# Transposed rows kept for the second layer, the root later, and the rates a step ahead

## The chip, the core and the metric

The kernel runs on one core of a Trainium2 chip. The metric is the device time in microseconds. Three runs of the kernel before took 3211.46 to 3213.27 us, with a median of 3212.13 us. PE is TensorE (PEld its weight loads), DVE is VectorE, ACT is ScalarE, POOL is GpSimd, SP is SyncE, whose queue issues all DMAs of the loops.

## The reference

Two graph layers over 8192 nodes with 128 channels and a dense 8192 x 8192 matrix `adj` of float32. Each layer is a residual around a layer norm and a relu:

```python
h = relu(layernorm(x))
msg = h @ W + B                                   # layer 1
sens = exp(-(1.0 / adj - 1.0) ** 2 / (2 * 0.25))
x = x + where(adj < 1.0, sens, 0.0) @ msg

h = relu(layernorm(x))                            # layer 2
h = relu(adj @ h @ gcn_w + gcn_b)
h = (h - mean) * rsqrt(var + eps) * ln_g + ln_b
xz = h @ w_in;  xc, z = split(xz)                 # 256 channels each
u = silu(causal_conv4(xc));  dbc = u @ w_xp       # 8 + 16 + 16 columns
dt = softplus(dbc[:, :8] @ w_dt + b_dt)
state = exp(dt * A) * state + dt * B * u          # along the 8192 nodes, 16 states
y = (state @ C + u * D_skip) * silu(z)
x = x + y @ w_out
```

## The kernel before

Both layers walk over `adj` in 16 groups `g` of 512 rows, and in each group over 16 tiles `k` of 512 columns, 1 MB each. A tile comes by DMA into one of four slots (`adj_slot`), with 128 rows by 4 on the partitions. For the product with the messages it has to lie the other way round, so TensorE transposes it, sixteen 128x128 blocks a tile, into PSUM (line 458 in layer 1, line 1115 in layer 2).

**Layer 1.** For one tile: VectorE zeroes what is 1 or more, in place in the slot (`mask`, line 337). TensorE transposes it into two halves of 1024 columns of PSUM. ScalarE takes the logarithm of each half into one of eight `edge` buffers (line 269), later `exp(-x)` in place, which is the reciprocal r (line 275). VectorE makes (r - 2) r of it (`exponent`, line 343), and ScalarE the weight `exp(-2 x - 2)` (`weigh`, line 261). TensorE multiplies it with the messages seven tiles later (line 470), into the accumulator `acc`. The code of each engine is a loop over groups with 16 unrolled steps; in step k ScalarE does logarithm k, weight k - 2, reciprocal k, and VectorE does mask k and exponent k - 2.

A group's end stands inside the next group's steps: `take_y` copies `acc` to `yt` at step 8 (line 349), TensorE turns it, `add_x` adds the residual (line 356) and takes the statistics, VectorE does the variance, ScalarE the square root by Ln and Exp (`group_root`, lines 244 and 246) at step 11, VectorE a Newton step, the norm (line 380) and the relu into `h2` (line 384). POOL does nothing in the loop of layer 1. The next group's first product waits for `yt`, since `acc` is one bank. SyncE stores the new rows of x to `out` at step 14.

**Layer 2** runs three groups at a time, each in another phase, in the same 16 steps. For group g the *product*: 16 transposes, four evictions by ScalarE (line 964) into the two `whole` buffers, and four products (line 1129; each shows as two matmul records). For group g - 1 the *prep*: the product with `gcn_w`, the norm, four products with `w_in`, the convolution on VectorE, u (line 1022), its product with `w_xp` (line 1164), the gate `sz` (line 1027), two products for dt, and the softplus, whose last part on VectorE begins at line 1032 in step 14. For group g - 2 the *items*, one of the 16 states in each step: ScalarE makes the rates `da` = exp(dt A) (`rates`, line 948), VectorE the scan over 512 nodes (line 1063), the input of the next scan (`feed`, line 1052) and the product with C (line 1072), and POOL adds that to y (line 785). Group 0 has a product alone and group 1 no items; the last groups have no product and no prep. SyncE loads the `adj` tiles again, and the rows of B and C broadcast from HBM.

The order is written out by hand and held by semaphores. Layer 2's loop holds two groups in one round.

## Time and profile before

| | us |
|---|---|
| median of three runs | 3212.13 |
| the profiled execution, its own time | 3214.94 |
| its span, first to last instruction | 3213.2 |
| TensorE busy | 3048.8 (95%) |
| VectorE busy | 2725.7 (85%) |
| ScalarE busy | 2566.1 (80%) |
| POOL busy | 794.6 (25%) |
| mean granted clock of TensorE | 0.973 |

The page's slices of the span (40 of them, busy share in tenths, granted clock in tenths of full speed):

```profile
PE   4999999999999999999999999999999999999865
DVE  7988888888888888881049999999999999999987
ACT  5899999999999999994467777777777677677642
POOL 3400000000000000000014444544444444444454
PEclk7999999999999999999999999999999999999988
DMA  7566666666666666664667767777777677777522
```

Layer 1 fills the first 18 slices: ScalarE at 9, VectorE at 8, POOL idle after the first two. Layer 2's first two groups are the next four slices, with VectorE and POOL low, and then all three phases run together. A busy share is a mean over such stretches. In what follows a "stretch" is always given by its times from the span's start. Idle time of an engine that no other waits for costs nothing.

### The profile page before, as it was taken

Reading aid. Unit: us, or ns where it says so; the run is one execution under the profiler, and the core shown is the slowest. Engines: PE = TensorE matmul, PEld = TensorE weight load, DVE = VectorE, ACT = ScalarE, POOL = GpSimd, SP = SyncE. Lnnn points to the kernel's source line nnn. Section 1 sums busy time; section 2 is a strip of 40 time slices with the busy share of each in tenths; the row PEclk is TensorE's granted clock in tenths of the full one; section 3 lists DMA queues with packets and bytes.
Section 4 is the critical chain, followed back from the end, with each engine's and each line's share of the span. In section 5 each row is a group of like instructions: output and inputs, shape, how many; then the busy total and the mean of one; then the engine's idle time right before and its main releaser. Section 6 shows DMA issues by size and latency. Waiting matters only on the chain.

```text
span 3213.2 us, 42526 instructions
## 1 busy us (share of the span) xinstructions
PE 3048.8 (95%) x13504; PEld 1825.2 (57%) x13504; DVE 2725.7 (85%) x2408; ACT 2566.1 (80%) x3084; POOL 794.6 (25%) x600
## 2 busy tenths in 40 slices
PE   4999999999999999999999999999999999999865
PEld 4665555555565555555655555555556555565422
DVE  7988888888888888881049999999999999999987
ACT  5899999999999999994467777777777677677642
POOL 3400000000000000000014444544444444444454
PEclk7999999999999999999999999999999999999988
DMA  7566666666666666664667767777777677777522
GB/s 223 161 203 195 197 198 191 196 192 202 202 202 192 200 198 194 193 198 147 184 220 277 273 243 257 276 272 256 257 253 278 244 270 270 252 252 266 207 88 86
DMA packets 329555, 696.21 MB, mean 217 GB/s; under 512 B 13865, under 2 KB 48178, under 8 KB 313010
## 3 DMA queue, kind: packets, MB, share of 16 engines
q1 hardware_dynamic: 329394, 694.28, 66.4%
q8 instruction: 75, 1.23, 0.2%
q14 instruction: 86, 0.70, 0.1%
HBM read 684.79 MB, written 9.44 MB: 216 GB/s over the span
## 4 chain that ended last, share of the span: by engine, by line
PE 34%; issue 29%; ACT 16%; POOL 12%; DVE 6%; SPq 1%; DMA 1%; ACTq 0%; POOLq 0%; DVEq 0%
PE ps_layer L470 14%; POOL y L785 10%; PE ps_layer L1129 7%; ACT edge L275 7%; ACT edge L269 7%; PE ps_layer L458 6%; PE ps_layer L1115 4%; DVE hs L1063 2%; ACT edge L261 1%; DVE adj_slot L337 1%; POOL whole L796 1%; PE ps_layer L1172 1%; DMA adj_slot<-in_adj_dram 1%; PE ps_layer L1164 1%; ACT whole L964 1%
## 5 line engine op out<-in xcount | busy, mean ns | idle before, releaser
L470 PE MATMUL ps_layer<-edge,msg 128*128 128x512 f32 x2048 | 939.8, 603 | 34.7 <-DVE yt L349 33.3
L1129 PE MATMUL ps_layer<-whole,h 128*128 128x512 f32 x2048 | 971.4, 597 | 0.0
L964 ACT ACTIVATE whole<-ps_layer 128x512 f32<-128x512 f32 x1024 | 555.2, 594 | 457.1 <-PE ps_layer L1115 455.9
L343 DVE SCALAR_TENSOR_TENSOR edge<-edge 128x2048 f32<-128x2048 f32 x256 | 598.2, 2337 | 155.9 <-ACT edge L275 155.7
L785 POOL TENSOR_TENSOR y<-y,hc 128x1024 f32<-128x1024 f32 x224 | 528.1, 2357 | 746.0 <-DVE hc L1072 745.7
L1063 DVE TENSOR_TENSOR_SCAN hs<-da,state,ps_layer 128x512 f32<-128x512 f32 x512 | 626.3, 1265 | 60.0 <-ACT da L948 50.4
L1115 PEld LDWEIGHTS ps_layer<-ident,adj_slot 128*128 128x128 f32 x4096 | 478.0, 141 | 269.3 <-issue 254.3
L470 PEld LDWEIGHTS ps_layer<-edge,msg 128*128 128x128 f32 x2048 | 376.2, 193 | 420.3 <-issue 418.8
L337 DVE SCALAR_TENSOR_TENSOR adj_slot<-adj_slot 128x2048 f32<-128x2048 f32 x256 | 590.4, 2306 | 17.5 <-DMA adj_slot<-in_adj_dram 16.3
L458 PEld LDWEIGHTS ps_layer<-ident,adj_slot 128*128 128x128 f32 x4096 | 467.4, 143 | 176.0 <-issue 85.3
L1115 PE MATMUL ps_layer<-ident,adj_slot 128*128 128x128 f32 x4096 | 538.8, 275 | 8.1 <-issue 7.7
L269 ACT ACTIVATE edge<-ps_layer 128x1024 f32<-128x1024 f32 x512 | 513.3, 1092 | 40.2 <-PE ps_layer L458 39.3
L458 PE MATMUL ps_layer<-ident,adj_slot 128*128 128x128 f32 x4096 | 505.9, 278 | 38.0 <-DVE adj_slot L337 37.9
L261 ACT ACTIVATE edge<-edge 128x2048 f32<-128x2048 f32 x256 | 510.1, 1993 | 3.4 <-DVE edge L343 3.4
L275 ACT ACTIVATE edge<-edge 128x2048 f32<-128x2048 f32 x256 | 509.0, 1988 | 0.1
L1129 PEld LDWEIGHTS ps_layer<-whole,h 128*128 128x128 f32 x2048 | 352.5, 192 | 251.2 <-issue 158.3
L948 ACT ACTIVATE da<-dt,a_sb 128x512 f32<-128x512 f32 x512 | 341.5, 722 | 59.6 <-DVE hs L1063 51.2
L805 POOL MEMSET state<- 128x32 f32 x1 | 0.1, 124 | 1373.0 <-DVE h L384 1373.0
L1052 DVE TENSOR_TENSOR ps_layer<-ps_layer,bc_sb 128x1024 f32<-128x1024 f32 x256 | 315.5, 1233 | 16.9 <-DVE ps_layer L1043 2.3
L1072 DVE TENSOR_TENSOR hc<-hs,bc_sb 128x1024 f32<-128x1024 f32 x224 | 295.0, 1317 | 6.2 <-DVE conv L1008 6.2
L1183 PE MATMUL ps_layer<-whole,ident 128*128 128x512 f32 x128 | 83.8, 789 | 62.4 <-POOL whole L796 62.4
L987 DVE BATCH_NORM_STATS2 stats<-hn 128x6 f32<-128x128 f32 x64 | 13.8, 279 | 96.1 <-ACT hn L870 96.1
(94 smaller groups left out, 1448.8 us busy)
## 6 DMA issues: line engine op xcount, KB each, us to landing
adj_slot<-in_adj_dram SPq DMA_DIRECT2D x512, 1024.0 KB, 5.8
bc_sb<-bc_rows SPq DMA_DIRECT2D x128, 1024.0 KB, 6.6
x_both<-in_x_dram SPq DMA_DIRECT2D x16, 256.0 KB, 6.3
out_dram<-x_both SPq DMA_DIRECT2D x16, 256.0 KB, 6.2
og<-out_dram SPq DMA_DIRECT2D x16, 256.0 KB, 7.3
out_dram<-og SPq DMA_DIRECT2D x16, 256.0 KB, 12.0
bc_rows<-xp SPq DMA_DIRECT2D x16, 64.0 KB, 2.6
b_bc<-in_L_gnn_B_dram SPq DMA_DIRECT2D x1, 512.0 KB, 16.1
```

The costliest lines, as they stand in the source:

```text
L261: nc.scalar.activation(e, e, ACT.Exp, scale=-2.0, bias=-2.0).then_inc(edge_ready, 1)
L269: nc.scalar.activation(edge[:, k % EDGES, s * 2 * BANK:(s + 1) * 2 * BANK], turn_ps[:, s, :], ACT.Ln, bias=TINY).then_inc(ln_done, 1)
L275: nc.scalar.activation(e, e, ACT.Exp, scale=-1.0).then_inc(recip_done, 1)
L337: nc.vector.scalar_tensor_tensor(out=a, in0=a, scalar=1.0, in1=a, op0=ALU.is_lt, op1=ALU.mult).then_inc(masked, 1)
L343: nc.vector.scalar_tensor_tensor(out=e, in0=e, scalar=2.0, in1=e, op0=ALU.subtract, op1=ALU.mult).then_inc(expo_done, 1)
L458: ins = nc.tensor.transpose(turn_ps[:, s, b * GR + r * P:b * GR + (r + 1) * P], adj_slot[:, k % SLOTS, r, (2 * s + b) * P:(2 * s + b + 1) ...
L470: ins = nc.tensor.matmul(acc, msg[:, j, :], edge[:, k % EDGES, b * GR:(b + 1) * GR], start=(j == 0), stop=(j == N // P - 1))
L785: nc.gpsimd.tensor_tensor(v, v, hc[:, k % 2], ALU.add).then_inc(y_added, 1)
L964: nc.scalar.activation(whole[:, k % 2, b, :], bank(b % 2), ACT.Identity).then_inc(kept, 1)
L1063: nc.vector.tensor_tensor_scan(hs[:, b, h, :], da[:, b, h, :], dbu[:, h, :], state[:, k, h:h + 1], ALU.mult, ALU.add).then_inc(scanned, 1)
L1115: ins = nc.tensor.transpose(bank(b % 2)[:, r * P:(r + 1) * P], adj_slot[:, k % SLOTS, r, b * P:(b + 1) * P], ident[:, :])
L1129: ins = nc.tensor.matmul(acc, h2[:, j, :], whole[:, k % 2, b, :], start=first, stop=last)
```

## The change

Layer 1 already transposes each tile that layer 2 transposes again. The change keeps a quarter of them.

- **Kept tiles** (`raw`: k = 2, 6, 10, 14 of every group but group 0). In layer 1 such a tile isn't masked in its slot. TensorE transposes it as it is. Its first half goes to a third area of PSUM, which held messages in group 0 alone. VectorE copies both halves to one of two `stage` buffers, and SyncE stores that buffer to HBM (`rows_turned`). VectorE then masks from `stage` into `edge`, and ScalarE takes one logarithm of 2048 elements in place, after the weight of tile k - 2 and not ahead of it. In layer 2 slot 2, which these tiles always had, is loaded with the kept rows as they are. TensorE multiplies straight from the slot, with no transposes and no evictions.
- **VectorE in layer 1** does the exponent first in a step and then the mask of the next tile that isn't kept, one step earlier than before. `take_y` stands at step 7 and `add_x` at step 11.
- **A group's norm in layer 1** (variance, Newton, norm and relu) goes to POOL, and ScalarE's `group_root` from step 11 to step 15. A new semaphore lets `take_y` wait until POOL has read `yt`'s memory.
- **Rates in layer 2**: `da` has four buffers and not two. In step k ScalarE makes the rates of state k + 1, and those of the next group's state 0 at the end of step 15.

The core of the diff:

```diff
+KEEP = 4
+KEPT = 2
+def raw(g, k):
+    return k % KEEP == KEPT and not (isinstance(g, int) and g == 0)
...
+        def keep_raw(g, q):
+            n = RAWS * (g - 1) + q
+            sp.wait_ge(copied, 2 * n + 4)
+            sp.dma_start(rows_turned[g, q], stage[:, q % 2]).then_inc(raw_kept[q % 2], 16)
...
+        for g in range(G):
+            variance(g)
+            newton(g)
+            norm_group(g)
+            pool.wait_ge(h2_ready, g + 1)
+            pool.sem_inc(rows_free, 1)
...
         def logarithm(g, k):
             c = K * g + k
+            if raw(g, k):
+                act.wait_ge(raw_masked, raw_no(g, k) + 1)
+                e = edge[:, k % EDGES, :]
+                nc.scalar.activation(e, e, ACT.Ln, bias=TINY).then_inc(ln_done, 2)
+                return
...
             for k in range(K):
+                if raw(g, k):
+                    weigh(g, k - 2)
                 logarithm(g, k)
-                weigh(g, k - 2)
+                if not raw(g, k):
+                    weigh(g, k - 2)
                 reciprocal(g, k)
-                if k == LAG + 4:
+                if k == K - 1:
                     group_root(act, g - 1)
...
+        def mask_raw(g, k):
+            c, n = K * g + k, raw_no(g, k)
+            q = k // KEEP
+
+            dve.wait_ge(raw_kept[q % 2], 16 * (RAWS // 2 * (g - 1) + q // 2 + 1))
+            for s in range(2):
+                dve.wait_ge(turned, 2 * c + s + 1)
+                nc.vector.tensor_copy(stage[:, q % 2, s * 2 * BANK:(s + 1) * 2 * BANK], slot_of(g, k, s)
+                                      ).then_inc(copied, 1)
+
+            after(dve, mm_done, c - EDGES + 1)
+            dve.wait_ge(copied, 2 * n + 4)
+            a = stage[:, q % 2]
+            nc.vector.scalar_tensor_tensor(out=edge[:, k % EDGES, :], in0=a, scalar=1.0, in1=a, op0=ALU.is_lt,
+                                           op1=ALU.mult).then_inc(raw_masked, 1)
...
+        def group(g):
             for k in range(K):
-                mask(g, k)
-                if k == LAG + 1:
+                if k == LAG:
                     take_y(g - 1)
                 exponent(g, k - 2)
-                if k == LAG + 3:
+                if raw(g, k):
+                    mask_raw(g, k)
+                else:
+                    mask_ahead(g, k)
+                if k == LAG + 4:
                     add_x(g - 1)
-                if k == LAG + 4:
-                    variance(g - 1)
-                if k == LAG + 6:
-                    newton(g - 1)
-                if k == LAG + 7:
-                    norm_group(g - 1)
...
+                    elif raw(g, k):
+                        sp.wait_ge(mm_done, K * g + k - SLOTS + 1)
...
+                    if raw(g, k):
+                        sp.dma_start(kept_rows, rows_turned[g, k // KEEP]).then_inc(adj_here[k % SLOTS], 16)
...
-            after(act, scanned, H * (K * (g - 2) + k - 1))
+            after(act, scanned, H * (K * (g - 2) + k - RATES + 1))
...
-                    if b == 1 and items_in(g):
-                        rates(g, par, k)
+                    if b == 1 and items_in(g) and k + 1 < K:
+                        rates(g, par, k + 1)
...
+                if k + 1 == K and items_in(g + 1):
+                    rates(g + 1, 1 - par, 0)
...
+            if raw(g, k):
+                pe.wait_ge(adj_here[k % SLOTS], 16 * (K // SLOTS * g + k // SLOTS + 1))
+                rows = kept_rows[:, b * GR:(b + 1) * GR]
+            else:
+                pe.wait_ge(kept, JB * plain_no(g, k) + b + 1)
+                rows = whole[:, k % 2, b, :]
```

VectorE in layer 1's loop, kernel before, from mask 7 to mask 9 (L337 is `mask`, L343 `exponent`, L349 `take_y`):

```order
L337 SCALAR_TENSOR_TENSOR adj_slot<-adj_slot 128x2048
L341 REGISTER_ALU
L343 SCALAR_TENSOR_TENSOR edge<-edge 128x2048
L335 ISA
L337 SCALAR_TENSOR_TENSOR adj_slot<-adj_slot 128x2048
L349 COPY yt<-ps_layer 128x512
L341 REGISTER_ALU
L343 SCALAR_TENSOR_TENSOR edge<-edge 128x2048
L337 SCALAR_TENSOR_TENSOR adj_slot<-adj_slot 128x2048
```

The changed kernel from exponent 4 to mask 8; tile 6 is kept (L483 is `exponent`, L463 and L469 `mask_raw`, L491 `take_y`, L453 `mask`):

```order
L483 SCALAR_TENSOR_TENSOR edge<-edge 128x2048
L462 ISA
L463 COPY stage<-ps_layer 128x1024
L462 REGISTER_ALU
L463 COPY stage<-ps_layer 128x1024
L467 ISA
L469 SCALAR_TENSOR_TENSOR edge<-stage 128x2048
L491 COPY yt<-ps_layer 128x512
L483 SCALAR_TENSOR_TENSOR edge<-edge 128x2048
L451 ISA
L453 SCALAR_TENSOR_TENSOR adj_slot<-adj_slot 128x2048
```

Step 6 now holds an exponent, two copies and a mask into `edge`; `take_y` stands ahead of exponent 5, where it stood between mask 8 and exponent 6.

TensorE in layer 2, step 2 of group 1, kernel before (L1115 transposes, L1129 products, L1141 and L1142 the product with `gcn_w`):

```order
L1142 MATMUL ps_layer<-gcn_w_sb,at 128x128
L1115 MATMUL ps_layer<-ident,adj_slot 128x128 x8
L1129 MATMUL ps_layer<-whole,h 128x512 x2
L1115 MATMUL ps_layer<-ident,adj_slot 128x128 x8
L1129 MATMUL ps_layer<-whole,h 128x512 x2
L1115 MATMUL ps_layer<-ident,adj_slot 128x128 x8
L1129 MATMUL ps_layer<-whole,h 128x512 x2
```

The same place in the changed kernel (L1258 transposes, L1277 products, L1290 `gcn_w`):

```order
L1290 MATMUL ps_layer<-gcn_w_sb,at 128x128
L1277 MATMUL ps_layer<-whole,h 128x512 x2
L1258 MATMUL ps_layer<-ident,adj_slot 128x128 x8
L1277 MATMUL ps_layer<-adj_slot,h 128x512 x2
L1258 MATMUL ps_layer<-ident,adj_slot 128x128 x8
L1277 MATMUL ps_layer<-adj_slot,h 128x512 x2
```

The transposes of tile 2 are gone, and the products of tile 2, in step 3, read `adj_slot` and not `whole`.

ScalarE in layer 2 around the first items, kernel before (L964 evictions, L948 rates, L859 `at`):

```order
L937 ACTIVATE zr<-xc 128x1024
L964 ACTIVATE whole<-ps_layer 128x512 x6
L948 ACTIVATE da<-dt,a_sb 128x512 x2
L964 ACTIVATE whole<-ps_layer 128x512 x2
L859 ACTIVATE at<-ps_layer 128x512
```

And in the changed kernel (L1105 evictions, L1089 rates, L1000 `at`):

```order
L1078 ACTIVATE zr<-xc 128x1024
L1105 ACTIVATE whole<-ps_layer 128x512 x4
L1089 ACTIVATE da<-dt,a_sb 128x512 x2
L1105 ACTIVATE whole<-ps_layer 128x512 x2
L1089 ACTIVATE da<-dt,a_sb 128x512 x2
L1105 ACTIVATE whole<-ps_layer 128x512 x2
L1000 ACTIVATE at<-ps_layer 128x512
```

The first rates stand at the end of step 15, ahead of step 0's evictions, and the next ones in step 0, where the first ones stood.

## Rows read from the trace of the kernel before

**Rows 1.** The page, busy time, share of the span and instructions of each engine.
```profile
PE 3048.8 (95%) x13504; PEld 1825.2 (57%) x13504; DVE 2725.7 (85%) x2408; ACT 2566.1 (80%) x3084; POOL 794.6 (25%) x600
```

**Rows 2.** Stretches: bounds, length, busy us of each engine, PEclk, DMA share, GB/s.
```profile
280.00:367.90 87.90, 85.60 (x389) 52.15 (x388) 76.75 (x55) 87.08 (x67) 0.00 (x0) 0.98 0.67 196
...
1600.00:1700.00 100.00, 100.00 (x436) 59.12 (x435) 50.44 (x59) 64.81 (x115) 18.11 (x15) 0.98 0.71 237
...
1880.00:2900.00 1020.00, 1007.02 (x4511) 599.20 (x4509) 955.06 (x959) 747.19 (x1309) 476.96 (x371) 0.99 0.74 262
```

**Rows 3.** Timeline of ScalarE in layer 1: start, duration, engine, line, operation.
```profile
813.18 2.17 ACT L269 ACTIVATE edge<-ps_layer 128x1024 f32<-128x1024 f32 x2
814.99 2.16 ACT L261 ACTIVATE edge<-edge 128x2048 f32<-128x2048 f32 x1
...
818.59 0.45 ACT L244 ACTIVATE root<-var 128x4 f32<-128x4 f32 x1
...
819.18 1.93 ACT L269 ACTIVATE edge<-ps_layer 128x1024 f32<-128x1024 f32 x2
```

**Rows 4.** Waits of 350 to 1420 us: total us, times, longest.
```profile
PE ps_layer L470 <- DVE yt L349: 29.9, 13, 2.3
ACT edge L269 <- PE ps_layer L458: 6.9, 10, 0.7
```

**Rows 5.** TensorE's timeline at one such wait, and the stretch behind it.
```profile
878.80 5.32 PE L470 MATMUL ps_layer<-edge,msg 128*128 128x512 f32 x8 [2.30 <-DVE yt L349]
...
878.80:882.00 3.20, 3.20 (x4) 0.50 0.80 285
```

**Rows 6.** TensorE's timeline in layer 2.
```profile
2313.26 1.04 PE L1115 MATMUL ps_layer<-ident,adj_slot 128*128 128x128 f32 x8
2314.14 1.88 PE L1129 MATMUL ps_layer<-whole,h 128*128 128x512 f32 x4
2315.86 1.04 PE L1115 MATMUL ps_layer<-ident,adj_slot 128*128 128x128 f32 x8
```

**Rows 7.** Line 1032 in two stretches: duration ns, start of first and last.
```profile
L1032 DVE SCALAR_TENSOR_TENSOR sig<-xc,sig x1: 1216/1216/1216, 1747.9 to 1747.9; 128x1024 f32<-128x1024 f32 x1
...
L1032 DVE SCALAR_TENSOR_TENSOR sig<-xc,sig x1: 1212/1212/1212, 3032.1 to 3032.1; 128x1024 f32<-128x1024 f32 x1
```

**Rows 8.** Waits of 1880 to 2900 us.
```profile
DVE hs L1063 <- ACT da L948: 33.7, 28, 1.9
```

**Rows 9.** Stretches: L1032 to u, and u to L1032.
```profile
2240.20:2307.50 67.30, 67.30 (x311) 41.16 (x309) 65.64 (x72) 48.45 (x89) 31.83 (x24) 1.00 0.68 240
2307.50:2337.90 30.40, 29.18 (x127) 16.40 (x127) 27.01 (x23) 23.45 (x39) 14.41 (x12) 1.00 0.88 319
```

**Rows 10.** TensorE's timeline at the product with u, groups 8 and 15.
```profile
2308.78 1.91 PE L1164 MATMUL ps_layer<-u,w_xp_sb 128*40 128x512 f32 x4 [1.22 <-DVE u L1022]
...
3001.12 3.00 PE L1164 MATMUL ps_layer<-u,w_xp_sb 128*40 128x512 f32 x4 [2.15 <-DVE u L1022]
```

**Rows 11.** VectorE: its timeline in layer 2, and groups by line (mean ns).
```profile
2299.13 2.45 DVE L1063 TENSOR_TENSOR_SCAN hs<-da,state,ps_layer 128x512 f32<-128x512 f32 x2
...
2303.89 2.44 DVE L1063 TENSOR_TENSOR_SCAN hs<-da,state,ps_layer 128x512 f32<-128x512 f32 x2
...
L1052 DVE TENSOR_TENSOR ps_layer<-ps_layer,bc_sb 128x1024 f32<-128x1024 f32 x256 | 315.5, 1233 | 16.9 <-DVE ps_layer L1043 2.3
...
L380 DVE TENSOR_SCALAR yt<-x_both,mean,root 128x128 f32<-128x128 f32 x64 | 17.8, 342 | 0.0
```

**Rows 12.** VectorE beside POOL in group 0, and mean durations by line.
```profile
93.38 3.98 DVE L343 SCALAR_TENSOR_TENSOR edge<-edge 128x2048 f32<-128x2048 f32 x1
...
L343 DVE SCALAR_TENSOR_TENSOR edge<-edge 128x2048 f32<-128x2048 f32 x256 | 598.2, 2337 | 155.9 <-ACT edge L275 155.7
...
L785 POOL TENSOR_TENSOR y<-y,hc 128x1024 f32<-128x1024 f32 x224 | 528.1, 2357 | 746.0 <-DVE hc L1072 745.7
L831 POOL TENSOR_TENSOR y<-u,d_sb 128x512 f32<-128x512 f32 x32 | 32.6, 1042 | 129.4 <-DVE u L1022 129.4
```

174 lines of the change are left out of this document (124 added, 50 removed).

## The prediction

> **What bounds the kernel now.** I first read the busy shares: TensorE 95%, VectorE 85%, ScalarE 80% of the span [rows 1]. That average hides two halves, so the next view is the table of stretches [rows 2]. In layer 1 ScalarE is busy 87.1 of 87.9 us (about a group), TensorE 85.6, VectorE 76.8. In layer 2's steady part TensorE is busy 1007 of 1020 us, VectorE 955, ScalarE 747; in layer 2's group 1, before any scan, TensorE is busy all of the time and VectorE half of it.
>
> Layer 1, by ScalarE's timeline: its three passes over a tile start 1.80 us apart, a tile is 5.41 us (813.18 to 818.59) and 16 tiles 86.6; the two small root instructions push the next tile back by 0.59 [rows 3]. So 87.15 is ScalarE's own work in a group. Beyond it, it waits for TensorE, 6.9 us over 12 groups [rows 4], 0.57 each: a period of 87.7. The cause is TensorE's wait for yt, 29.9 us in 13 waits [rows 4]: TensorE idles 2.3 us, and the next eight matmul records take 5.32 us instead of 3.60, because the granted clock is 0.50 there, which is 1.2 and not 2.4 GHz [rows 5]. One such wait costs 2.3 + 1.7 = 4.0 us.
>
> Layer 2: eight transposes take 0.88 us and the four matmul records behind them 1.72 [rows 6]. A tile has two such pairs, 1.75 + 3.44 = 5.19 us. The instruction that begins VectorE's end of the softplus (L1032) starts at 1747.9 in group 2 and at 3032.1 in group 15 [rows 7]: 13 periods of 98.8 us. By the busy shares of the steady part TensorE works 97.5 of them, VectorE 92.5, ScalarE 72.4.
>
> **The change in layer 2.** One tile in four is no longer transposed or evicted. TensorE loses 4 x 1.75 = 7.0 us a group and needs 90.5, so VectorE with 92.5, of which nothing goes, becomes the longest. That bounds the gain at 98.8 - 92.5 = 6.3 a group, and at 0 below. How much of VectorE's idle 6.3 stays? 33.7 of 1020 us are waits of a scan for its rates da [rows 8], 3.3 a group. The rates a step ahead, in four buffers, remove these. The rest is waits on its own results, the loop's branch and hand-overs.
>
> To see what is late next I cut a period at two instructions: from u (L1022) to L1032 30.4 us, in which VectorE works 27.0 and TensorE 29.2; from L1032 to the next u 67.3, with VectorE at 65.6 and TensorE at 67.3 [rows 9].
> - Long part: TensorE loses two kept tiles, 3.5, so VectorE decides, whose idle 1.7 is mostly on itself. As a mean over odd and even groups (the loop's branch is in every second) I put 67.0 for the 67.5 of before.
> - Short part: u goes to TensorE, through ScalarE to sz, then come two dt products, Abs, Exp, Identity, Ln, and VectorE again. This chain runs through TensorE's order. Kept tiles 10 and 14 take 0.88 + 1.75 = 2.6 out of it. But TensorE is now ahead of VectorE when it comes to u. At a group's step 0 its lead is 6.6 us: from u on TensorE needs 31.7 us to there by the steps above, VectorE 38.3. Then VectorE needs 56.1 us to u (ten steps of 4.76 [rows 11] and 8.5 of statistics, Newton, convolution and og), TensorE 59.1 to its product with u (eight full tiles, two kept, and the group's other products). The lead left is 3.6 us, and TensorE waits as long. In an ordinary group before it waited 1.2, and that product (L1164) took 1.91; the one time that it waited 2.15 it took 3.00 [rows 10]. The transposes behind that one ran slow too, and 1.7 us were lost in all. I take this loss in every group: 30.4 - 2.6 + 1.7 = 29.5.
> The new period is 67.0 + 29.5 = 96.5, 2.3 less than 98.8; over 14 periods -32 us. Without the fall of the clock it would be about 94.8, 4.0 less.
>
> Group 1 has no scans, so TensorE is the bound and loses its 7.0; I keep 6 for hand-overs. Group 0 keeps no tile, and the last groups have no product. Layer 2: -38 us.
>
> The load of a kept tile is issued three steps ahead of its use, more than 15 us, since its slot is held until the products are done. At the queues' share of 0.74 [rows 2] I cost it at nothing; the cover gone, TensorE would wait.
>
> **The change in layer 1.** All transposes stay. ScalarE's two logarithms of 1024 take 1.80 together and one pass over 2048 takes 1.80 [rows 3], so one logarithm for two gains nothing, and its 87.15 stay.
> The copy of acc moves ahead of the exponent and to step 7, so that yt is ready when TensorE is done with tile 7's transposes. I take the yt wait away whole, and with it ScalarE's 0.57 a group.
> VectorE gets two copies out of PSUM per kept tile. The nearest rows are the product out of PSUM with 1024 elements, 1.23 [rows 11], and half a pass of 2048 out of SBUF, 1.15; I take 1.2, so 8 x 1.2 = 9.6 a group. It gives up the norm (four of 0.34 [rows 11] and one of 0.43), variance and Newton (eleven of 0.17): 3.7. That makes 76.8 + 9.6 - 3.7 = 82.7 of 87.15.
> The path around a kept tile is narrow. Let T be the start of the logarithm one tile earlier. VectorE's exponent can start at T + 0.3, the two copies end at T + 4.9, the mask into edge at T + 7.2. ScalarE, whose exponential is moved ahead there, wants the result at T + 7.2. So I expect a stall of about 0.1 at each kept tile, and add_x (1.6 us) uses up the spare time of its four tiles.
> POOL now works beside this. In group 0 a VectorE exponent beside a POOL pass takes 3.98 us where the mean is 2.34 [rows 12], 1.64 more; a POOL pass of that size is 2.36 by itself [rows 12]. So POOL takes some 0.7 of its busy time from VectorE. It gets 12 instructions of 128x4, each between nothing and the 1.04 of a 128x512 pass [rows 12], and about two 128x512 passes: 2 to 15 us, which cost VectorE 1.5 to 10. I take 2.5, because instructions of four elements should be near the low end. VectorE then needs 85.2 of 87.15. With so little room I put 1.4 us of stall on ScalarE in a group; less 0.57 it is +0.8, a period of 88.5, and +12 us in 15 groups. The bounds are -0.6 a group (-9 us) and +5.6 (VectorE at 82.7 + 10, +84).
> The Trainium skill ("SBUF — State Buffer", Who interferes with whom) says that a VectorE instruction with two SBUF inputs and a GpSimd one that reads SBUF exclude each other for a whole instruction. By that rule the price would be more than POOL's share above, and it speaks against the change: rival 2.
> The root on ScalarE stands four tiles later, some 30 us behind the statistics; only POOL waits for it. The copies to HBM add 1 MB to each 4 MB of loads, so the queues' 0.67 [rows 2] becomes about 0.84. Four slots hide that, but the mask now comes a step earlier, and where a load lands late VectorE would wait.
>
> **Sum.** -38 + 12 = -26 on this execution's own 3214.9 us (span 3213.2 and 1.7 around it): 3189. The execution lies 2.8 above the median of the runs, 3212.1, so I forecast 3186.
>
> **Rivals.**
> 1. TensorE's spare time is spent without a fall of the clock, in several short waits. For it: waits of 1.2 us cost no clock today. Against: its lead meets one gate, u. Layer 2 then gives 14 x 4.0 + 6 = 62, layer 1 costs 6: 3156. Chance 0.22.
> 2. Layer 1 goes over to VectorE. The place is the masks and exponents beside POOL's 17 instructions. If each of these holds VectorE up by 0.4 us it needs 82.7 + 6.8 = 89.5, with a stall of 1 us at the kept tiles 90.6: +2.9 a group, +44 us. With layer 2's -38 it is 3218, slower. It decides from (87.15 - 82.7)/17 = 0.26 us each. For it: the 3.98 us. Against: twelve of the 17 are tiny. By the skill's rule each POOL instruction may also wait 2.3 us for VectorE, eight variance steps 18 us, inside the 30. Chance 0.18.
> 3. Layer 2 barely moves. VectorE's own share is 0.936 already, and scans and hand-overs may get in each other's way: 0.7 a group, -10, with -6 for group 1 and layer 1's +12 it is 3208, no change. Against it: the 3.3 us for da go by construction. Chance 0.12.
> The forecast keeps 0.48.
>
> **How the numbers follow.** What this measurement can tell from no change is 0.2%, 6.4 us. Rival 1 reaches down to 3144 where layer 1 gains a little, rival 2 to 3224 and, at a small chance, beyond: range 3144 to 3224. Faster: nearly all of the forecast's 0.48, rival 1's 0.22 and some of rival 3, 0.72; same 0.10; slower 0.18, nearly all of it rival 2.
>
> **What would show it.** In layer 2: a period of 96.5 from one softplus end to the next; no scan waits for da; TensorE waits 3 us or more for u and its product with u takes 3.0 us; VectorE is busy 96%. In layer 1: no wait for yt; ScalarE waits 0.1 to 0.5 us for the mask of a kept tile, four times a group; a period of 88.5. The prediction is wrong if a logarithm waits for TensorE or a mask for a load in layer 1, if POOL's chain holds up the copy of acc, or if TensorE waits for the load of kept rows.

## The result, and the profile after

Four runs of each kernel on one chip gave 3185.56 us after (3182.61 to 3190.17) against 3211.81 before (3211.46 to 3213.27). The ratio is 0.9919, with the 95% interval 0.9907 to 0.9930: 0.8% faster. The forecast was 3186, so the total came out within half a microsecond. Its parts did not: layer 1 came out better and layer 2 worse than forecast, and that the two misses cancel is luck, as shown below.

The execution profiled after took 3187.2 us, with a span of 3185.4, against 3214.9 and 3213.2 before. The page's busy shares after:

```profile
PE 2970.0 (93%) x12544; PEld 1711.4 (54%) x12544; DVE 2802.9 (88%) x2272; ACT 2457.5 (77%) x2784; POOL 1125.7 (35%) x872
```

Against [rows 1] TensorE lost 79 us and VectorE gained 77. The span is 28 us shorter though the sum of the busy time on these two is nearly unchanged: what matters is which of them was late.

The stretches of [rows 2], layer 1's group and layer 2's steady part, now read (bounds, length, busy us of TensorE, its weight loads, VectorE, ScalarE, POOL, granted clock, DMA share, GB/s), with all of 600 to 1400 us ahead of them:

```profile
600.00:1400.00 800.00, 776.81 (x3514) 463.81 (x3513) 748.99 (x417) 794.30 (x563) 199.74 (x153) 1.00 0.80 244
1880.00:2900.00 1020.00, 964.14 (x3877) 534.61 (x3876) 961.94 (x968) 675.20 (x1152) 476.79 (x377) 0.97 0.73 265
280.00:367.90 87.90, 85.53 (x389) 51.01 (x387) 82.50 (x47) 87.44 (x63) 22.24 (x17) 1.00 0.80 243
```

In layer 2 TensorE is busy 964.1 of 1020 us and no longer 1007.0, and part of the 964 is products at the lower clock. VectorE is at 961.9, or 94%, where the forecast said 96%. In layer 1 ScalarE is still the one without spare time: 794.3 of 800.

**Layer 2, from one softplus end to the next.** The instruction that begins VectorE's end of the softplus is L1175 now. Its starts in groups 1, 2 and 15 (operation, count, shortest, median and longest ns, then first and last start):

```profile
L1175 DVE SCALAR_TENSOR_TENSOR sig<-xc,sig x1: 1226/1226/1226, 1648.6 to 1648.6; 128x1024 f32<-128x1024 f32 x1
L1175 DVE SCALAR_TENSOR_TENSOR sig<-xc,sig x1: 1218/1218/1218, 1739.7 to 1739.7; 128x1024 f32<-128x1024 f32 x1
...
L1175 DVE SCALAR_TENSOR_TENSOR sig<-xc,sig x1: 1215/1215/1215, 3003.9 to 3003.9; 128x1024 f32<-128x1024 f32 x1
```

Thirteen periods take 1264.2 us, 97.25 each, where it was 98.8 [rows 7] and the forecast said 96.5. The time from group 1 to group 2 fell from 97.2 (1650.7 to 1747.9) to 91.1.

TensorE at the product with u (start, duration, engine, line, in brackets the idle time before it and what ended it), and the stretch of that product:

```profile
2296.46 3.44 PE L1312 MATMUL ps_layer<-u,w_xp_sb 128*40 128x512 f32 x4 [3.60 <-DVE u L1165]
```

```profile
2296.40:2299.90 3.50, 3.44 (x5) 0.67 (x5) 3.50 (x4) 1.06 (x1) 2.28 (x1) 0.55 1.04 371
```

TensorE waits 3.60 us for u, the 3.6 of the forecast, and four products that took 1.91 behind a wait of 1.22 [rows 10] take 3.44, at a granted clock of 0.55, near the lower of the two levels (1.2 GHz). In the other groups between 1880 and 2900 us that wait 3.5 to 3.6 us, the four products take 2.4 to 3.6. Two groups of this same execution paid nothing:

```profile
2589.04 1.91 PE L1312 MATMUL ps_layer<-u,w_xp_sb 128*40 128x512 f32 x4 [1.81 <-DVE u L1165]
...
2977.39 1.91 PE L1312 MATMUL ps_layer<-u,w_xp_sb 128*40 128x512 f32 x4 [3.79 <-DVE u L1165]
```

Before 2589.04 TensorE had waited 2.12 us for a late load, longer than in any other group, and its wait for u was short. At 2977.39 the wait was the longest of all and the clock stayed at 1.00 all the same, so the length of the wait alone does not decide. The time from u to L1175 in these two groups is 27.6 and 27.8 us, where it is 29.1 to 30.4 in the other groups from 3 to 14.

Across 1880 to 2900 us, TensorE's and VectorE's longest waits in this kernel (total, times, longest):

```profile
PE ps_layer L1312 <- DVE u L1165: 37.5, 11, 3.6
PE ps_layer L1258 <- DMA adj_slot<-in_adj_dram: 14.2, 10, 2.1
...
DVE sz L1170 <- ACT sig L993: 25.7, 11, 3.3
DVE hs L1206 <- POOL state L926: 8.0, 3, 2.7
DVE hs L1206 <- ACT da L1089: 5.2, 2, 2.6
```

The waits for the rates da, 33.7 us before [rows 8], are down to 5.2. These two waits are hardly for da, whose record had ended over 4 us before the scan began; they stand at the start of every second group, and "Open" below comes back to them. In the place of the 33.7 stand 25.7 us for sz, 2.3 in each group. They follow from TensorE's late product: ScalarE takes xp out of its result before it works on sig, and VectorE's sz waits for sig.

**Layer 1.** The copy of acc, kernel before (L349) and after (L491), first and last of fifteen groups:

```profile
L349 DVE COPY yt<-ps_layer x15: 682/684/686, 175.9 to 1405.8; 128x512 f32<-128x512 f32 x15
```

```profile
L491 DVE COPY yt<-ps_layer x15: 682/684/685, 175.5 to 1411.2; 128x512 f32<-128x512 f32 x15
```

That is 87.85 us a group before and 88.26 after. So layer 1 lost 0.41 us a group. The wait for yt is gone entirely. The wait of ScalarE for a mask in 350 to 1420 us:

```profile
ACT edge L377 <- DVE edge L469: 1.5, 4, 0.5
```

The mask of a kept tile (L469) held ScalarE up four times in twelve groups, not four times in each. But the timeline of ScalarE at a kept tile shows another cost:

```profile
880.76 1.94 ACT L377 ACTIVATE edge<-edge 128x2048 f32<-128x2048 f32 x1
882.73 1.91 ACT L389 ACTIVATE edge<-edge 128x2048 f32<-128x2048 f32 x1
```

L377 is the logarithm of a kept tile, L389 the reciprocal of the same tile, which now follows it directly, since the exponential that used to stand between them was moved ahead. From start to start is 1.97 us, not 1.80, and the same at the next kept tile (902.58 to 904.55). The reciprocal reads what the logarithm has just written; where the exponential stands between them again ("The order at a kept tile", below), the 0.17 us are gone. Four times 0.17 is 0.68 a group.

POOL in the same layer (a line of its helper, 350 to 1400 us: busy us, mean ns, idle before), and VectorE's two masks:

```profile
L118 POOL TENSOR_TENSOR mean<-stats 128x4 f32<-128x4 f32 x12 | 26.0, 2169 | 613.2 <-DVE stats L502 613.2
L483 DVE SCALAR_TENSOR_TENSOR edge<-edge 128x2048 f32<-128x2048 f32 x191 | 438.6, 2296 | 56.9 <-ACT edge L389 55.6
L453 DVE SCALAR_TENSOR_TENSOR adj_slot<-adj_slot 128x2048 f32<-128x2048 f32 x143 | 326.8, 2286 | 6.7 <-DMA adj_slot<-in_adj_dram 6.7
```

An addition over four elements takes POOL 2.1 us, about as long as a VectorE mask, while the masks take 2.29 us, as they did before. The timeline shows what POOL does in these 2.1 us (POOL, then VectorE):

```profile
820.30 2.17 POOL L118 TENSOR_TENSOR mean<-stats 128x4 f32<-128x4 f32 x1 [51.09 <-DVE stats L502]
...
832.10 0.20 POOL L125 TENSOR_TENSOR var<-var,work 128x4 f32<-128x4 f32 x1
```

```profile
820.13 2.28 DVE L483 SCALAR_TENSOR_TENSOR edge<-edge 128x2048 f32<-128x2048 f32 x1
...
831.60 2.35 DVE L463 COPY stage<-ps_layer 128x1024 f32<-128x1024 f32 x2
```

Beside an exponent the addition ends when the exponent ends; beside the copies out of PSUM an addition of the same size takes 0.20 us. So POOL waits for VectorE's instruction and not the other way round. It has the time: its variance was ready 14 us before the root in each group. VectorE pays a little at one place: the exponent that runs beside POOL's norm takes 2.45 us in each of the twelve groups, 0.16 more.

### The profile page after: what moved, and what is told of

It is laid out like the page before. It is cut to its first block, busy times and chain, and to the rows that moved or that the text cites. A ratio compares the mean times of both kernels' runs of the same rounds, so it can differ in the third digit from the quotient of the medians.

```text
span 3185.4 us, 40495 instructions
## 1 busy us (share of the span) xinstructions
PE 2970.0 (93%) x12544; PEld 1711.4 (54%) x12544; DVE 2802.9 (88%) x2272; ACT 2457.5 (77%) x2784; POOL 1125.7 (35%) x872
## 4 chain that ended last, share of the span: by engine, by line
issue 36%; ACT 26%; POOL 14%; PE 11%; DVE 9%; DMA 2%; SPq 1%; ACTq 0%; POOLq 0%; DVEq 0%
POOL y L925 12%; ACT edge L389 9%; ACT edge L383 8%; ACT edge L370 4%; PE ps_layer L1277 4%; ACT edge L377 3%; DVE hs L1206 3%; DMA adj_slot<-in_adj_dram 2%; PE ps_layer L600 2%; PE ps_layer L1258 2%; PE ps_layer L588 1%; DVE edge L483 1%; POOL y L972 1%; DVE adj_slot L453 1%; DVE stage L463 1%
## 5 line engine op out<-in xcount | busy, mean ns | idle before, releaser
L1277 PE MATMUL ps_layer<-whole,h 128*128 128x512 f32 x1568 | 741.0, 603 | 0.1
L1105 ACT ACTIVATE whole<-ps_layer 128x512 f32<-128x512 f32 x784 | 424.1, 593 | 328.3 <-PE ps_layer L1258 320.4
L483 DVE SCALAR_TENSOR_TENSOR edge<-edge 128x2048 f32<-128x2048 f32 x256 | 599.3, 2341 | 75.2 <-ACT edge L389 73.7
L588 PEld LDWEIGHTS ps_layer<-ident,adj_slot 128*128 128x128 f32 x4096 | 462.3, 143 | 242.7 <-ACT edge L383 131.1
L588 PE MATMUL ps_layer<-ident,adj_slot 128*128 128x128 f32 x4096 | 520.4, 280 | 74.8 <-DVE adj_slot L453 45.7
L370 ACT ACTIVATE edge<-edge 128x2048 f32<-128x2048 f32 x256 | 493.4, 1927 | 3.0 <-DVE edge L483 3.0
L389 ACT ACTIVATE edge<-edge 128x2048 f32<-128x2048 f32 x256 | 491.0, 1918 | 2.0
L1258 PEld LDWEIGHTS ps_layer<-ident,adj_slot 128*128 128x128 f32 x3136 | 364.1, 141 | 227.1 <-issue 210.2
L453 DVE SCALAR_TENSOR_TENSOR adj_slot<-adj_slot 128x2048 f32<-128x2048 f32 x196 | 452.6, 2309 | 25.0 <-DMA adj_slot<-in_adj_dram 24.8
L1258 PE MATMUL ps_layer<-ident,adj_slot 128*128 128x128 f32 x3136 | 411.2, 274 | 20.6 <-DMA adj_slot<-in_adj_dram 16.1
L1277 PEld LDWEIGHTS ps_layer<-whole,h 128*128 128x128 f32 x1568 | 277.8, 193 | 260.3 <-issue 211.2
L383 ACT ACTIVATE edge<-ps_layer 128x1024 f32<-128x1024 f32 x392 | 380.4, 1026 | 35.7 <-PE ps_layer L588 31.7
L1089 ACT ACTIVATE da<-dt,a_sb 128x512 f32<-128x512 f32 x512 | 341.0, 720 | 83.8 <-DVE hs L1206 39.7
L118 POOL TENSOR_TENSOR mean<-stats 128x4 f32<-128x4 f32 x16 | 32.8, 2047 | 817.9 <-DVE stats L502 817.9
L1277 PE MATMUL ps_layer<-adj_slot,h 128*128 128x512 f32 x480 | 227.0, 595 | 0.0
```

The lines of the kernel that those rows point to most:

```text
L370: nc.scalar.activation(e, e, ACT.Exp, scale=-2.0, bias=-2.0).then_inc(edge_ready, 1)
L383: nc.scalar.activation(edge[:, k % EDGES, s * 2 * BANK:(s + 1) * 2 * BANK], slot_of(g, k, s), ACT.Ln, bias=TINY).then_inc(ln_done, 1)
L389: nc.scalar.activation(e, e, ACT.Exp, scale=-1.0).then_inc(recip_done, 1)
L453: nc.vector.scalar_tensor_tensor(out=a, in0=a, scalar=1.0, in1=a, op0=ALU.is_lt, op1=ALU.mult).then_inc(masked, 1)
L483: nc.vector.scalar_tensor_tensor(out=e, in0=e, scalar=2.0, in1=e, op0=ALU.subtract, op1=ALU.mult).then_inc(expo_done, 1)
L588: ins = nc.tensor.transpose(slot_of(g, k, s)[:, b * GR + r * P:b * GR + (r + 1) * P], adj_slot[:, k % SLOTS, r, (2 * s + b) * P:(2 * s + b ...
```

## The experiments

Ratios are to the kernel before, run beside it on the same chip (medians 3212.79 for the first four, 3212.84 for the next four, 3211.24 for the last three). The period of layer 2 is that from group 2 to 15, taken as above.

**Half of layer 2's change by itself.** To the kernel before, the rates a step ahead in four buffers, and nothing else:

```
-    da = sb("da", [P, 2, H, GR])
+    da = sb("da", [P, RATES, H, GR])
...
-                    if b == 1 and items_in(g):
-                        rates(g, par, k)
+                    if b == 1 and items_in(g) and k + 1 < K:
+                        rates(g, par, k + 1)
```

> The kernel before with layer 2's rates a step ahead in four buffers and nothing else. My theory: TensorE sets layer 2's period (97.5 of 98.8 us busy), the scans' waits for da (3.3 us a group) are idle time of an engine that is not the bound. So the waits go and the time stays: 3212 within 3 us. Rival: the waits for da hold up u and with it TensorE (it waits 1.2 us for u in every second group); then up to 0.6 us a group goes, 3204.

3219.44 us, ratio 1.0018 (1.0009 to 1.0028); the period is 99.36 instead of 98.8. The theory held in its first half: VectorE's waits for da are gone (one of 1.1 us is left), and that gives nothing back. But the time did not stay either. It is 6.7 us longer, beyond the 3 us that were allowed and clear of the noise, and neither theory nor rival had that. All of it is in the part from one softplus end to the next u, 68.2 us in the mean before and 68.8 here. At the start of every second group ScalarE stands idle 3.4 to 3.9 us ahead of an eviction, for nothing that the profile shows (before, it stood idle 2.8 to 3.1 us there, which the view puts to TensorE). Why the rates make that longer was not tried. VectorE's two longest waits of 1880 to 2900 us in this kernel:

```profile
DVE sig L1035 <- ACT zr L938: 18.9, 10, 1.9
DVE sz L1030 <- ACT sig L853: 14.1, 10, 1.4
```

With TensorE at 1005 us of 1020, a wait that VectorE doesn't have at one place it has at the next hand-over behind TensorE's work.

**The other half.** The kernel after, with two buffers and the rates in their own step again:

```
-RATES = 4
+RATES = 2
...
-                    if b == 1 and items_in(g) and k + 1 < K:
-                        rates(g, par, k + 1)
+                    if b == 1 and items_in(g):
+                        rates(g, par, k)
...
-                if k + 1 == K and items_in(g + 1):
-                    rates(g + 1, 1 - par, 0)
```

> The changed kernel with the rates as before (two buffers, in their own step). My theory: TensorE has 7 us a group less, but a scan waits for its rates, which ScalarE makes in the same step behind two evictions; VectorE loses 3 us a group again, at a period of 98 to 100 instead of 97.25: 3195 to 3215. Rival: once TensorE is ahead, ScalarE runs ahead too, the waits for da vanish by themselves and the four buffers are worth nothing: 3186.

3201.85 us, ratio 0.9964 (0.9949 to 0.9979); the period is 98.47. The waits for da are back, on a TensorE that has spare time:

```profile
DVE hs L1204 <- ACT da L1089: 35.4, 21, 3.1
```

The theory held, with its 3195 to 3215 and 98 to 100. So the kept tiles by themselves (with layer 1's change) give 11 us, the rates by themselves -7, and the two together 26 to 28. The rates alone leave TensorE as the bound, and the kept tiles alone leave VectorE its waits. They cannot be priced one by one.

**The wait for u.** In the kernel after, TensorE reaches its wait for u with the last two products of step 10 still to do. Here they go first:

```
-                    if b == 1 and prep_in(g):
+                    if b == (3 if k == 10 else 1) and prep_in(g):
                         prep(g, par, k)
```

> The changed kernel, with TensorE's wait for u and its product with u behind step 10's last two products (tile 9) and not ahead of them. My theory: between u and the end of the softplus the chain through TensorE decides (29.2 us, VectorE works 26.9 and waits 2.1 for sz). The two products (1.8 us) come out of the chain, the wait for u falls to 1.8 us and the clock stays up (another 1.5). VectorE then decides at 27.1: 2.1 us a group over 14 groups, 3157. Rival: VectorE is the bound anyhow and the wait for sz only moves to the next hand-over: 3186 within 4.

3161.49 us, ratio 0.9843 (0.9826 to 0.9859), 24 us under the kernel after; the period is 95.2. TensorE's wait and product in it:

```profile
1901.44 1.91 PE L1312 MATMUL ps_layer<-u,w_xp_sb 128*40 128x512 f32 x4 [1.87 <-DVE u L1165]
```

and the steady part, where VectorE is busy 984 of 1020 us and waits for sz no more:

```profile
1880.00:2900.00 1020.00, 976.41 (x3978) 548.77 (x3977) 984.15 (x986) 691.30 (x1179) 491.09 (x385) 0.98 0.75 271
```

Behind a wait of 1.87 us the clock didn't fall here. 1.7 us of work put ahead of the wait made it shorter by as much, and took off the 1.5 us of slow products as well: 3.60 less the 1.72 of four such products [rows 6] is about the 1.87 that is left. The time from u to L1175 is 26.9 us in twelve groups in succession, and VectorE works 26.9 of it: there it is the bound, as the theory had it. This is rival 1 of the prediction in a kernel one line away, 5 us above its 3156.

**The clock, with the wait left in place.** In the kernel after, TensorE transposes the identity 32 times ahead of its wait for u, into two PSUM banks that are free then. The results are not used.

```
             if k == 10:
+                if product_in(g):
+                    pe.wait_ge(kept, JB * plain_no(g, 10))
+                    for n in range(FILL):
+                        nc.tensor.transpose(bank(n // 4 % 2)[:, n % 4 * P:(n % 4 + 1) * P], ident[:, :],
+                                            ident[:, :])
                 pe.wait_ge(u_ready, g)
```

> The changed kernel, with 32 transposes of the identity on TensorE ahead of its wait for u, 3.5 us of work whose result is not used. My theory: the wait is 3.6 us, so they fill it, the clock does not fall, the product with u takes 1.9 instead of 3.4 us, and the chain behind it is 1.5 us shorter: 1.5 us a group over 14 groups, 3165; in group 1 and where the wait is shorter the filler costs up to 3 us once. Rival: the fall of the clock is paid in time that nobody waits for: 3186 or slower.

3173.37 us, ratio 0.9877 (0.9860 to 0.9893); the period is 95.7. All 64 products with u of the execution:

```profile
L1318 PE MATMUL ps_layer<-u,w_xp_sb x64: 592/592/623, 1626.7 to 3056.8; 128*40 128x512 f32 x64
```

None took over 0.623 us, and the granted clock of 1880 to 2900 us is 1.00, where the kernel after had 0.97. Nothing useful is done in those 3.66 us of transposes, so the 1.55 us a group are what the fall of the clock costs. The filler itself costs 4.6 us in groups 1 and 2, where TensorE is the bound (L1176 of group 2 starts at 1744.3, not 1739.7); that is 4.6 of the 8 us by which the total missed while the period came out; where the others are was not looked for.

**The wait for sz by itself.** In the kernel after, ScalarE's two passes over sig go to the end of step 10, ahead of its evictions for step 11:

```
                 nc.scalar.activation(xp[:, :], misc[0:BC + RANK, :], ACT.Identity).then_inc(xp_read, 1)
-            if k == 11:
                 invert(0, 4, g, sig_z)
                 invert(1, 4, g, sig_z)
```

> The changed kernel, with ScalarE's two inversions for the gate sz at the end of step 10, ahead of tile 11's evictions, and not at the end of step 11. Theory: VectorE's wait for sz (2.1 us a group) goes, but the softplus at the end of the same chain hangs on TensorE's dt products, not on sz; VectorE then waits 2 us there instead, and the evictions come a little later: 3184 to 3192. Rival: sz is the one thing that VectorE waits for, and the 2.1 us come back whole: 3157.

3182.85 us, ratio 0.9912 (0.9897 to 0.9928), 2 to 3 us under the kernel after, with intervals that overlap, and 26 us over the rival's 3157. The wait for sz, 25.7 us, is gone, and this is in the list now:

```profile
DVE sig L1174 <- ACT zr L1077: 19.6, 10, 3.5
```

The wait moved one hand-over down the chain u, product, xp, dt, logarithm. It was never sz's; it is the lateness of the chain behind TensorE's product.

**The order at a kept tile.** In the kernel after, the exponential of two tiles back goes behind the kept tile's logarithm again, as at other tiles:

```
-                if raw(g, k):
-                    weigh(g, k - 2)
                 logarithm(g, k)
-                if not raw(g, k):
-                    weigh(g, k - 2)
+                weigh(g, k - 2)
```

> The changed kernel, with ScalarE's exponential of tile k - 2 behind a kept tile's logarithm, in the order of all other tiles. Theory: VectorE's mask into edge is ready just when ScalarE wants it in the order of the change, 7.2 us behind the logarithm of the tile before; here it is wanted 1.8 us sooner, so ScalarE waits 1.8 at each kept tile and saves 0.17 of pipeline drain between logarithm and reciprocal: +1.6 us at 60 tiles, 3280. Rival: VectorE has room (94% busy) and is ahead by itself after the first stall of a group: +0.5 us a tile, 3215.

3287.64 us, ratio 1.0231 (1.0211 to 1.0251), 102 us over the kernel after where the theory had 95. ScalarE at a kept tile, and the sum over 350 to 1420 us:

```profile
890.84 1.92 ACT L377 ACTIVATE edge<-edge 128x2048 f32<-128x2048 f32 x1 [1.59 <-DVE edge L466]
892.66 1.89 ACT L370 ACTIVATE edge<-edge 128x2048 f32<-128x2048 f32 x1
894.46 1.89 ACT L389 ACTIVATE edge<-edge 128x2048 f32<-128x2048 f32 x1
```

```profile
ACT edge L377 <- DVE edge L466: 87.6, 45, 3.1
```

1.95 us at each of 45 kept tiles. The step of the prediction that put the mask's result at T + 7.2 stands: an order that asks for it one pass (1.8 us) earlier waits about that long. With the exponential (L370) between the logarithm and the reciprocal, the starts are 1.82 and 1.80 us apart: the 1.97 of the change's own order comes from the two standing in succession.

**The wait for yt by itself.** To the kernel before, only the copy of acc one step earlier:

```
                 mask(g, k)
-                if k == LAG + 1:
+                if k == LAG:
                     take_y(g - 1)
```

> The kernel before with the copy of acc one step earlier, between mask 7 and exponent 5 of layer 1, and nothing else. Theory: TensorE's wait for yt (2.3 us and 1.7 us of fallen clock in each of 15 groups) goes, and with it ScalarE's 0.57 us a group: -8 us, 3204. Rival: VectorE now waits for the last product of the group instead, the exponent comes late, and the time is 3212 or more.

3201.08 us (3196.1 to 3208.66 in seven runs), ratio 0.9965 (0.9953 to 0.9977): 12 us less, where the theory had 8. The copies start at 174.1 and, fourteen groups later, at 1392.5: 87.03 us a group, 0.82 less than before. TensorE's wait for yt is gone; VectorE waits for TensorE's sum instead (`DVE yt L349 <- PE ps_layer L470`, 23.1 us in 12 waits), which cost nothing in layer 1, where VectorE is 88% busy. In the stretch 600 to 1400 ScalarE is then busy 799.7 of 800 us. So the change in layer 1 is a gain of about 12 us, which the kernel before could have had by itself, and some 18 us of cost for keeping the tiles, to make the 5.8 us that were lost. Of this cost, 88.26 less 87.03 or 1.23 us a group, 0.68 are the logarithm and reciprocal in succession, 0.13 the root's place (0.72 us from 845.55 to the next eviction, before 0.59 [rows 3]) and 0.13 the mask waits; the rest is not located.

**The kernel after once more**, on the second chip:

> The changed kernel itself, for a comparison on the same chip with the others of this study: 3186.

3185.07 us, ratio 0.9921 (0.9908 to 0.9935).

**POOL beside VectorE.** In the kernel after, POOL gets eight more instructions of 128x512 in each group of layer 1, behind its norm, whose results don't change what is computed: in one version with two inputs from SBUF, in the other with one. The version with two:

```
+            for m in range(4):
+                for n in range(2):
+                    ins = nc.gpsimd.tensor_tensor(b0_bc[:, 4 * n:4 * n + 4, :], b0_bc[:, 4 * n:4 * n + 4, :], b0_bc[:, 4 * n:4 * n + 4, :], ALU.add)
+                    ins.then_inc(extra, 1)
+                pool.wait_ge(extra, 2 * (4 * g + m + 1))
```

> The changed kernel, with eight more POOL instructions behind each group's norm in layer 1: tensor_tensor 128x512 with both inputs in SBUF, on a buffer that is no longer read. By itself such a pass takes 1.04 us (the product for y, 128x512), 8.3 us a group. Theory 1 (the prediction's 0.7 of POOL's time, from masks of 3.98 us in group 0): VectorE loses 5.8 us a group and has room for 4.5, so ScalarE waits: +1.5 to 3 us a group, 3207 to 3230. Theory 2: short POOL instructions wait for VectorE's masks and never hold one up, as the 17 of the change seem to: 3185 within 4, each of the eight taking 2 to 3 us.

3246.55 us, ratio 1.0114 (1.0099 to 1.0130), 61 us over the kernel after, and beyond the ranges of both theories. The timelines of VectorE and of POOL in one group (four of the eight in the record of POOL), and then POOL's eight by line, 350 to 1400 us:

```profile
892.02 3.12 DVE L459 SCALAR_TENSOR_TENSOR adj_slot<-adj_slot 128x2048 f32<-128x2048 f32 x1
...
910.30 2.34 DVE L469 COPY stage<-ps_layer 128x1024 f32<-128x1024 f32 x2
```

```profile
887.66 11.43 POOL L353 TENSOR_TENSOR b_bc<-b_bc 128x512 f32<-128x512 f32 x4 [0.18 <-POOL h L343]
```

```profile
L353 POOL TENSOR_TENSOR b_bc<-b_bc 128x512 f32<-128x512 f32 x91 | 266.3, 2944 | 4.7 <-POOL h L343 2.0
```

Each mask or exponent beside them takes 3.12 us instead of 2.29, 0.83 more, and each of POOL's passes 2.94 where 1.04 is what one of 128x512 takes by itself [rows 12]. Between 350 and 1400 us, 11.4 groups, 80 of VectorE's instructions are slow in this way, 5.8 us a group. That is the 5.8 of theory 1, and 0.7 of the eight passes' own 8.3 us, the share that the prediction used. What theory 1 had too low is what follows from it: the group takes 92.5 us and not 88.26, 4.3 more where 1.5 to 3 were expected. The copies out of PSUM hardly meet the eight: only the first copy at 910.30 runs into the last of them (which ends at 911.27), and the two copies take their usual 2.34.

> The same with eight tensor_scalar of 128x512, one input in SBUF each, whose like (the relu into h2) took 1.5 us. Theory 1: they hold VectorE up as those with two inputs do: 3207 to 3230. Theory 2: 3185 within 4. If this one stays and the one with two inputs doesn't, it is the second input that counts.

3198.27 us, ratio 0.9958 (0.9943 to 0.9973), 13 us over the kernel after. POOL's instruction takes 2613 ns in the mean. A mask beside it:

```profile
874.29 2.69 DVE L459 SCALAR_TENSOR_TENSOR adj_slot<-adj_slot 128x2048 f32<-128x2048 f32 x1
```

So neither expectation held: an instruction with one input does press on the masks, by 0.40 us each and not 0.83. In time that is a fifth of the price (13 us against 61), since VectorE has some 5 us a group to spare and the first part of a loss is free.

**Off VectorE.** In the version with the late u, the product that makes sz goes from VectorE's step 12 to POOL's step 11:

```
+                if k == 11 and prep_in(g):
+                    pool.wait_ge(sig_z, g)
+                    pool.wait_ge(xz_ready, 4 * g)
+                    after(pool, y_gated, g - 2)
+                    nc.gpsimd.tensor_tensor(sz[:, 1 - par], zr[:, :, :], sig[:, :, :], ALU.mult).then_inc(sz_ready, 1)
...
-                nc.vector.tensor_tensor(sz[:, 1 - par], zr[:, :, :], sig[:, :, :], ALU.mult).then_inc(sz_ready, 1)
```

> The kernel of late_u, with the product for the gate sz (128x1024, both inputs in SBUF) on POOL at step 11 and not on VectorE. Theory: late_u leaves VectorE as layer 2's bound (96.5% busy), so each us taken from it comes off the period: 1.15 us a group over 14 groups, 3161 - 16 = 3145. Rival: POOL's pass (2.36 us by itself) runs beside VectorE's products hc, which have two inputs in SBUF as well, and each costs the other what was saved: 3158 to 3165; or the softplus chain, whose Abs waits for sz, is the bound again: 3161 to 3175.

3158.46 us (3156.42 to 3161.33), ratio 0.9837 (0.9823 to 0.9850): 3 us under the late u, where the intervals overlap. The theory's 3145 did not come; the rival's 3158 to 3165 did. VectorE loses one product of 1.21 us a group, and its product hc has become slower, since POOL's sz stands beside it (late u first, then this version, 1880 to 2900 us):

```profile
L1215 DVE TENSOR_TENSOR hc<-hs,bc_sb 128x1024 f32<-128x1024 f32 x171 | 225.1, 1316 | 4.9 <-DVE conv L1151 4.9
```

```profile
L1215 DVE TENSOR_TENSOR hc<-hs,bc_sb 128x1024 f32<-128x1024 f32 x171 | 243.1, 1422 | 4.9 <-DVE conv L1156 4.9
```

18.0 us in 11 groups is 1.6 a group, more than the 1.2 saved. It is one hc in each group, the one that runs beside POOL's sz, and it takes 2.5 to 3.4 us instead of 1.22. The work moved off VectorE came back as a slower VectorE instruction. The late u, with or without this, is the best kernel of this study, 0.8% below the one after.

## Why the prediction was right, and where it was not

**By span.** 27.8 us were gained against 26 forecast. Layer 1 lost 5.8 in fourteen periods of 0.41, against 12 forecast for 15 groups. From its last copy of acc to the softplus end of group 1, 7.5 were gained (5.4 late at 1411.2, 2.1 early at 1648.6) against 6 for group 1. The fourteen periods behind it gained 26.1 against 32: 6.1 the first, where TensorE still was the bound and the forecast had 2.3, and 20.0 the other thirteen, where it had 30. Start and end cancel, 0.4 each way. So layer 1 came out 6 us better than forecast and layer 2 4.4 worse, and the total hides both. The mechanism was right; the half microsecond is luck.

**Right.** That TensorE gives up being layer 2's bound, and VectorE takes over. TensorE waited for u and the clock fell there. The waits for da all but went. The short part, from u to the softplus end, was put at 29.5 and is 29.2. The yt wait went whole, VectorE's 82.7 us a group in layer 1 were 82.5, and POOL's chain never held up the copy of acc.

**Half right.** The lead of TensorE at u was worked out as 3.6 us, and the wait is 3.6. But the working left out TensorE's waits for loads in layer 2 (14.2 us in ten of them, all for tiles that are not kept, 10.3 in the late u), which should come out of the same lead; yet the wait is 3.60 behind a load wait of 1.57 (at 2272.79) and behind none (at 1904.81), so the agreement is in part luck. What these load waits cost is not known, as no run took them away. Of its own signs of being wrong the prediction met one: in layer 1 a mask waited for a load once a group, 0.9 us at most and 6.7 in twelve groups. TensorE waited 0.5 at most for a mask behind that, and ScalarE, the bound, not at all. And VectorE in layer 2 is busy 94%, not 96.

**The term that was mis-sized in layer 2** is the long part, from the softplus end to the next u: 67.0 was forecast. Two groups of the kernel after in succession, cut at the starts of L1175 and L1165 (u), so long, short, long, short; columns as in the stretches above:

```profile
2227.80:2295.20 67.40, 63.49 (x272) 37.02 (x270) 65.74 (x73) 43.95 (x80) 31.77 (x24) 1.00 0.70 252
2295.20:2324.40 29.20, 27.94 (x102) 14.00 (x103) 26.93 (x24) 20.48 (x32) 14.42 (x12) 0.94 0.84 303
2324.40:2393.20 68.80, 63.75 (x272) 36.88 (x270) 64.52 (x73) 43.98 (x79) 30.79 (x24) 1.00 0.68 246
2393.20:2422.50 29.30, 28.04 (x102) 14.13 (x103) 26.91 (x24) 20.46 (x32) 14.42 (x12) 0.94 0.84 301
```

The short part is 29.2 and 29.3 (29.5 forecast), the long one 67.4 and 68.8, 68.1 in the mean. The step that failed stands in the prediction itself: it took 67.5 and 30.4 as the parts of before, and they add up to 97.9, not to the period of 98.8. One group's 67.3 had been read [rows 9], and only 0.2 was added for the branch. The next group of before, cut at the same instructions:

```profile
2337.90:2407.60 69.70, 68.21 (x309) 41.88 (x309) 65.13 (x73) 47.50 (x87) 31.81 (x24) 0.98 0.67 233
```

69.7, so the mean long part of these two groups of before was 68.5. Carried through with 68.5, the forecast's own steps give 68.0 + 29.5 = 97.5, and 97.25 was measured. Over all thirteen periods the long part is 68.2 in the mean before and 68.0 after, the short one 30.5 and 29.3. So the change gains 1.3 of its 1.5 us a period between u and the softplus end, where 0.9 was forecast, and next to nothing in the long part, where the forecast's 67.0 is 1.0 too low.

**The terms that were mis-sized in layer 1.** POOL's price on VectorE, 2.5 us a group, was 0.16: the masks kept 2.29 us, but for the one exponent beside POOL's norm. It was taken from the one exponent of 3.98 us beside a POOL pass [rows 12], as if instructions of four elements pressed in proportion to their busy time; here they were the ones to wait. For long passes with two inputs the 0.7 was right, as the version with eight more of them shows. With VectorE at 82.5 of 88.26 the stall of 1.4 us on ScalarE did not come: it waited for the mask of a kept tile four times in twelve groups, 1.5 us in all. Against that, the cost of a logarithm and a reciprocal of the same tile in succession, 0.68 us a group, was not in the sum; ScalarE was put at 87.15 and 794.3 of 800 us make 87.6. And the wait for yt was worth 0.82 us a group and not 0.57, as the kernel before with the early copy shows. The balance is -0.82 + 1.23 = +0.41, where the forecast had -0.57 + 1.4 = +0.8.

The Trainium skill ("SBUF — State Buffer", Who interferes with whom) says that a two-input VectorE instruction and a GpSimd one that reads SBUF exclude each other for a whole instruction. The trace agrees for POOL's short instructions, which took 2.1 us beside masks of 2.29 and 0.20 beside copies out of PSUM. It agrees in part for long ones: 3.12 us for a mask is 0.83 more, less than the 1.04 of the POOL pass that ran beside it, and beside passes with one input it is 0.40 more. The eight variance steps, for which rival 2 took 18 us by the Trainium skill's rule, took 12.0 (820.30 to 832.30).

**The rivals.** Rival 1 (3156, chance 0.22), in which the spare time goes in short waits, didn't happen, since the lead did meet one gate. The late u shows its mechanism, the clock held up, at 3161: its short part is 26.9 us, better than rival 1's 27.8, and its long part 68.2 and not 67.0, the same mis-sized term as above. Rival 2 (3218, chance 0.18) fell on its price: it needed 0.26 us an instruction and got 0 for the twelve of four elements and 0.16 in all for the other five; the version with eight long instructions shows that the mechanism exists, at 0.83 us for each mask beside them, and makes the kernel slower than before. Rival 3 (3208, chance 0.12), that scans and hand-overs get in each other's way, did not come either. The halves of the change, each alone (3219 and 3202), come near it, the whole does not.

**Open.** Every second long part is 1.5 us longer than its neighbours (68.8 to 68.9 against 67.2 to 67.4, in all but the last). It is the one in which the loop of layer 2 branches. At that place, at 2338.01 and four more times between 1880 and 2900 us, VectorE idles 2.6 to 2.7 us ahead of a scan; the view puts three of these waits to POOL's copy of the state and two to da, though the ScalarE record of that da begins at 2332.19 and takes 1.33. Before, VectorE idled 1.1 to 1.2 us there, and ScalarE 2.8 to 3.1. In the kernel after ScalarE idles 1.4 to 1.6 us for nothing the profile shows just before the scan's place, 3.4 to 3.9 with the rates alone, and 2.3 to 4.4 in the late u, where TensorE then waits up to 4.7 for it. So some of what the change and the late u should give is lost there. That the branch is the cause was not tried. Nor is it known why the clock fell behind most of the long waits for u and not behind the one at 2977.39.

## What to carry to other kernels

Work out the lead that the former bound will have at its next gate before counting what it saves: 3.6 us of idle TensorE cost another 1.5 us of slow products in most groups here, and putting 1.7 us of its own work ahead of the wait gave back 24 us, nearly as much as the change itself. Two changes that work on two engines close to the bound have to be priced together: -11 and +7 alone were -26 to -28 together. When a period is cut into parts for an estimate, the parts have to be cut at the same instructions in several groups, and must add up to the period.

## What had not been expected of the hardware

- POOL's instructions on 128x4 took about 2.1 us beside VectorE's masks and ended with them, took 0.20 beside its copies out of PSUM, and cost the masks nothing. Eight of 128x512 with two inputs took 2.94 each and made each mask beside them 3.12 instead of 2.29; with one input 2.61, and the mask 2.69.
- A ScalarE pass that reads what the pass right before it wrote starts 1.97 us behind it; with another pass between them the starts are 1.80 and 1.82 apart.
- Behind waits of 3.5 to 3.6 us TensorE's four products with u took 2.4 to 3.6 us instead of 1.91, with the granted clock at 0.55 in one such stretch; behind one wait of 3.79 they took 1.91. Behind waits of 1.20 to 1.88 they took 1.91, behind four of 1.93 to 2.21 anything from 1.91 to 3.64, and with 3.66 us of unused transposes in the wait 1.91 in every group.
